# A fused attention and mixture kernel: order of the score maxima and of the units that fill two PSUM banks

## The edit

VectorE takes the two maxima of a step pair one behind the other at the even step. An evacuation stands one step behind its filling on both engines (two steps behind for the sums R on VectorE and for the key units X on ScalarE), and the weight splits come last in a step. V2 and V3 of a batch are filled at steps 0 and 2 of its own turn instead of at the end of the turn before; the other units have other steps. The routing weights are computed in a function of their own (`weigh`) two steps after RS, and the bias part GB of a batch is filled in the turn after its routing, with one more such unit (GY) in the tail. The waits of TensorE and SyncE follow these places. The GpSimd program computes the routing norm between its two halves of `split_x`.

```diff
@@ -44,18 +44,26 @@
 
 
 PROJ = ["TX", "TC", "Q0", "Q1", "L0", "L1", "X0", "X1", "X2", "X3", "V0", "V1", "V2", "V3"]
-OUT = ["R3", "WO0", "WO1"]
-RECIP = ["R0", "R1", "R2"]
-ROUTE = ["RX", "RS", "GT", "GB"]
-FIRST_AT = [("TX", 4), ("TC", 5), ("Q0", 6), ("R0", 7), ("Q1", 7), ("L0", 8), ("L1", 9), ("X0", 10), ("R1", 11), ("X1", 11),
-            ("X2", 12), ("X3", 13), ("V0", 14), ("R2", 15), ("V1", 15), ("V2", 16), ("V3", 17)]
-MID_AT = [("R3", 1), ("WO0", 2), ("WO1", 4), ("TX", 5), ("TC", 6), ("Q0", 7), ("R0", 7), ("Q1", 8), ("L0", 8), ("L1", 9),
-          ("X0", 9), ("RX", 10), ("X1", 10), ("R1", 11), ("RS", 11), ("X2", 12), ("X3", 13), ("GT", 14), ("V0", 15),
-          ("R2", 15), ("V1", 16), ("GB", 16), ("V2", 17), ("V3", 17)]
-LS_AT = [MID_AT[0], MID_AT[1], ("LS", 3)] + MID_AT[2:]
-LAST_AT = [("R3", 1), ("WO0", 2), ("LS", 3), ("WO1", 4), ("R0", 7), ("RX", 9), ("R1", 11), ("RS", 12), ("GT", 14), ("R2", 15), ("GB", 16)]
-START_AT = [(u, 0) for u in PROJ]
-TAIL_AT = [(u, 0) for u in OUT + ["LS"] + ROUTE + ["LZ"]]
+VALUES = [("V2", 0), ("V3", 2)]
+NEXT = [("TX", 6), ("TC", 7), ("Q0", 8), ("Q1", 9), ("L0", 10), ("L1", 11), ("X0", 12), ("X1", 13), ("X2", 14), ("X3", 15),
+        ("V0", 16), ("V1", 17)]
+SUMS = [("R0", 7), ("R1", 11), ("R2", 15)]
+OUT_AT = [("R3", 1), ("WO0", 4), ("WO1", 5)]
+ROUTE_AT = [("RX", 12), ("RS", 14), ("GT", 17)]
+LATE_ROUTE_AT = [("RX", 10), ("RS", 12), ("GT", 16)]
+LISTED_AT = [("LS", 3), ("GB", 3)]
+
+
+def in_order(*plans):
+    return sorted(sum(plans, []), key=lambda unit: unit[1])
+
+
+START_AT = [(u, 0) for u in PROJ if u not in ("V2", "V3")]
+FIRST_AT = in_order(VALUES, NEXT, SUMS)
+SECOND_AT = in_order(VALUES, OUT_AT, NEXT, SUMS, ROUTE_AT)
+MID_AT = in_order(VALUES, LISTED_AT, OUT_AT, NEXT, SUMS, ROUTE_AT)
+LAST_AT = in_order(VALUES, LISTED_AT, OUT_AT, SUMS, LATE_ROUTE_AT)
+TAIL_AT = [(u, 0) for u in ("R3", "LS", "GB", "WO0", "WO1", "RX", "RS", "GT", "GY", "LZ")]
 SB = 3
 PB = 3
 LAST_STEP = STEPS + 3
...
-    plans = [START_AT, FIRST_AT, MID_AT] + [LS_AT] * (B - 3) + [LAST_AT, TAIL_AT]
+    plans = [START_AT, FIRST_AT, SECOND_AT] + [MID_AT] * (B - 3) + [LAST_AT, TAIL_AT]
...
+def values_of(t, u):
+
+    return t.parity if u in ("V2", "V3") else 1 - t.parity
...
             sp.wait_ge(pv_done, STEPS // 2 * (B - 1))
-            for n in range(2):
-                sp.wait_ge(unit_freed[n], last_turn().freed_before(n))
-            sp.wait_ge(kx_lo, IC * B)
             for i, e in enumerate((E - 3, E - 2)):
+                if e == E - 2:
+                    sp.wait_ge(unit_filled, last_turn().nth("V3"))
...
-                    split_x(2 * t.b + 3)
+                    split_x(2 * t.b + 3, 0)
                     norm_route(2 * t.b + 2)
+                    split_x(2 * t.b + 3, 1)
                     split_kx(t.b + 1, 1 - t.parity)
...
@@ -603,7 +621,7 @@
                                          ACT.Copy, scale=SK / (SX * SW)).then_inc(ql_hi, 1)
                     return
                 elif u[0] == "V":
-                    last = nc.scalar.activation(v[nxt][:, int(u[1]), :], bank[:], ACT.Copy, scale=1.0 / (SX * SW))
+                    last = nc.scalar.activation(v[values_of(t, u)][:, int(u[1]), :], bank[:], ACT.Copy, scale=1.0 / (SX * SW))
                 elif u[0] == "R" and u[1].isdigit():
                     nc.scalar.activation(oT[:, int(u[1])], bank[:, 0:N], ACT.Copy).then_inc(unit_freed[t.bank(u)], 1)
                     return
@@ -618,6 +636,10 @@
                                 else 16 * (2 * e + n // 2 + 1))
                 else:
                     act.wait_ge(whole_loaded[e - (E - 3)], 32)
+                if e == E // 2 and n == 0:
+                    act.wait_ge(xhat_ready, B)
+                if e == E - 3 and n == 0:
+                    act.wait_ge(unit_filled, last_turn().nth("V3"))
                 if isinstance(e, int) and e >= E - 2:
                     act.wait_ge(whole_split, 4 * (e - (E - 3)))
                 act.sem_inc(split_passed, 1)
@@ -630,8 +652,6 @@
 
             def turn(t):
                 for s in range(LAST_STEP):
-                    for e, n in splits_due(t, s):
-                        split_hi(e, n)
                     if 2 <= s < STEPS + 2:
                         i = s - 2
                         act.wait_ge(pt_filled, STEPS * t.b + i + 1)
@@ -644,11 +664,13 @@
                         act.wait_ge(negmax_ready, STEPS * t.b + s + 1)
                         nc.scalar.activation(p[:, s % PB], psS[s % SB][:], ACT.Exp, bias=negmax[:, s:s + 1],
                                              accum_out=rowsum[:, t.parity, q, hh:hh + 1]).then_inc(exp_done, 1)
-
-                    for u in [u for u in t.due(s - 1) if u[0] == "X"] + [u for u in t.due(s) if u[0] != "X"]:
+                    if t.has_prev and s == t.at["RS"] + 2:
+                        exp_gap(t)
+
+                    for u in [u for u in t.due(s - 2) if u[0] == "X"] + [u for u in t.due(s - 1) if u[0] != "X"]:
                         evacuate(t, u)
-                        if u == "RS":
-                            exp_gap(t)
+                    for e, n in splits_due(t, s):
+                        split_hi(e, n)
...
-            act.wait_ge(pv_done, STEPS // 2 * (B - 1))
-            for n in range(2):
-                act.wait_ge(unit_freed[n], last_turn().freed_before(n))
...
@@ -787,17 +806,23 @@
                 V.tensor_tensor(gap[:], top[:, :, 1], top[:, :, 0], ALU.subtract).then_inc(gap_ready, 1)
                 dve.drain()
                 V.tensor_copy(idxf[:], idx[:, :, 0:TOPK])
+                dve.drain()
+                flat = [P, QT * TOPK, E]
+                V.tensor_tensor(pick[:], iota.unsqueeze(1).to_broadcast(flat),
+                                idxf[:].rearrange("p q k -> p (q k)").unsqueeze(2).to_broadcast(flat), ALU.is_equal)
+                dve.drain()
+                picks = pick[:].rearrange("p (q k) e -> p q k e", k=TOPK)
+                V.tensor_tensor(chosen[:], picks[:, :, 0, :], picks[:, :, 1, :], ALU.add)
+
+            def weigh(t):
+
                 dve.wait_ge(egap_ready, t.b)
                 V.tensor_scalar(den[:], egap[:], 1.0, None, ALU.add)
                 dve.drain()
                 flat = [P, QT * TOPK, E]
                 V.reciprocal(w12[:, :, 0], den[:])
-                V.tensor_tensor(pick[:], iota.unsqueeze(1).to_broadcast(flat),
-                                idxf[:].rearrange("p q k -> p (q k)").unsqueeze(2).to_broadcast(flat), ALU.is_equal)
                 dve.drain()
                 V.tensor_tensor(w12[:, :, 1], egap[:], w12[:, :, 0], ALU.mult)
-                picks = pick[:].rearrange("p (q k) e -> p q k e", k=TOPK)
-                V.tensor_tensor(chosen[:], picks[:, :, 0, :], picks[:, :, 1, :], ALU.add)
                 dve.drain()
                 V.tensor_tensor(gk[:], pick[:], w12[:].rearrange("p q k -> p (q k)").unsqueeze(2).to_broadcast(flat), ALU.mult)
                 V.tensor_copy(w_all[:, bass.ds(QT * (t.b - 1), QT), :], w12[:])
...
-                elif u == "GB":
-                    tiles = x_all[:, bass.ds(QT * (t.b - 1), QT), :]
+                elif u in ("GB", "GY"):
+                    tiles = x_all[:, bass.ds(QT * (t.b - 2 + (u == "GY")), QT), :]
                     freed(t, u, V.tensor_tensor(tiles, bank[:].rearrange("p (q d) -> p q d", q=QT), tiles, ALU.add))
...
@@ -888,26 +913,31 @@
 
             def turn(t, nth_in, nth_route):
                 for s in range(LAST_STEP):
-                    if s < STEPS:
-                        dve.wait_ge(s_filled, STEPS * t.b + s + 1)
-                        V.tensor_reduce(negmax[:, s:s + 1], psS[s % SB][:], AX.X, ALU.max,
-                                        negate=True).then_inc(negmax_ready, 1)
-                    for e, n in splits_due(t, s):
-                        split_lo(e, n)
-                    if t.has_next and s == 2:
+                    if s < STEPS and s % 2 == 0:
+                        for i in (s, s + 1):
+                            dve.wait_ge(s_filled, STEPS * t.b + i + 1)
+                            V.tensor_reduce(negmax[:, i:i + 1], psS[i % SB][:], AX.X, ALU.max,
+                                            negate=True).then_inc(negmax_ready, 1)
+                    if t.has_next and s == 1:
                         stats_in(t.b + 1)
                     if t.has_next and s == 4:
                         xhat_in(t.b + 1, nth_in)
-                    if s >= 5 and (s - 5) % 4 == 0:
-                        invert_sums(t, (s - 5) // 4)
-                    for u in t.due(s):
+                    for u in [u for u in t.due(s - 2) if u in ("R0", "R1", "R2", "R3")]:
                         evacuate(t, u)
-                    if t.has_prev and s == 5:
+                    for u in [u for u in t.due(s - 1) if u not in ("R0", "R1", "R2", "R3")]:
+                        evacuate(t, u)
+                    if s >= 6 and (s - 6) % 4 == 0:
+                        invert_sums(t, (s - 6) // 4)
```

(52 more changed lines are left out.)

## The program it belongs to

```python
def setup_inputs(seed=0): ...   # x, ctx: (8, 256, 256) f32; Wq (256,512), Wkv (256,1024), Wo (512,256)
                                # W1 (8,256,1024), W2 (8,1024,256), Wr (256,8)

def _L0_xattn_ref(x, latents, ...):            # x is ctx_1024, latents is layernorm(x)
    xn = layer_norm(x, gamma_x, beta_x)
    ln = layer_norm(latents, gamma_l, beta_l)
    q = ln @ Wq
    k_x, v_x = split(xn @ Wkv)                 # 8 heads of 64
    k_l, v_l = split(ln @ Wkv)
    k_x = rope_rotate_k(k_x)
    k = jnp.concatenate([k_x, k_l], axis=2)    # 512 keys per batch
    v = jnp.concatenate([v_x, v_l], axis=2)
    sim = jnp.einsum('bhid,bhjd->bhij', q * scale, k)
    attn = jax.nn.softmax(sim, axis=-1)
    return (attn @ v) @ Wo

def _L0_ffn_ref(x, W1, b1, W2, b2, Wr, br):    # x is layernorm(x)
    scores = xf @ Wr + br
    _, top_idx = jax.lax.top_k(scores, 2)
    router_weights = softmax(where(chosen, scores, -inf))
    h = gelu(einsum('td,edp->etp', xf, W1) + b1)
    y = einsum('etp,epd->etd', h, W2) + b2
    return einsum('te,etd->td', router_weights, y)

x = x + _L0_xattn_ref(ctx_1024, _layernorm(x), ...)
x = x + _L0_ffn_ref(_layernorm(x), ...)
```

## The kernel as it stood

| | |
|---|---|
| median of 3 runs | 797.51 us (796.48 to 800.06) |
| profiled execution, its own time | 799.13 us |
| its span in the profile | 797.3 us |
| granted TensorE clock, mean | 0.939 |
| busy, PE / PEld | 637.4 us (80%) / 489.8 us (61%) |
| busy, DVE / ACT / POOL | 481.3 us (60%) / 416.5 us (52%) / 149.7 us (19%) |
| PE busy in 220 to 280 us (in the attention part) | 49.39 us of 60 |
| PE busy in 460 to 800 us | 268.38 us of 340 |

### One profiled run, no edit

How to read it: one execution, slowest core, us unless ns; L and a number is a source line. 1 busy time by engine, 2 the same in 40 slices (tenths; PEclk the granted TensorE clock), 3 DMA queues, 4 the chain that set the end, 5 groups by cost and what they waited for, 6 DMA issues and landing times.

```text
span 797.3 us, 18293 instructions
## 1 busy us (share of the span) xinstructions
PE 637.4 (80%) x6327; PEld 489.8 (61%) x6328; DVE 481.3 (60%) x1171; ACT 416.5 (52%) x1028; POOL 149.7 (19%) x204
## 2 busy tenths in 40 slices
PE   1969878798698788788788786453999999999960
PEld 1547556366366456456456454343999999999950
DVE  4456467366566566566665668744766666666635
ACT  3376565365364374464465477401656555555536
POOL 2120121020020020021011000002333333333320
PEclk9999999799999999999999999665999999999995
DMA  8311010002001002002002072100111111111118
GB/s 287 121 32 49 1 64 5 0 2 67 2 1 67 1 1 68 1 2 67 1 1 67 28 258 73 53 14 28 40 46 53 39 53 46 46 53 41 51 34 316
DMA packets 28421, 43.39 MB, mean 54 GB/s; under 512 B 3832, under 2 KB 21056, under 8 KB 28352
## 3 DMA queue, kind: packets, MB, share of 16 engines
q1 hardware_dynamic: 23168, 31.69, 12.0%
q0 software_dynamic: 3840, 10.49, 4.1%
q10 hardware_dynamic: 1360, 0.53, 0.2%
HBM read 33.40 MB, written 9.44 MB: 54 GB/s over the span
## 4 chain that ended last, share of the span: by engine, by line
issue 57%; PE 27%; POOLq 9%; DMA 2%; ACT 2%; DVE 2%; DVEq 0%; SPq 0%; POOL 0%; ACTq 0%
PE psO L1230 13%; PE psS L1218 10%; PE psT L1218 3%; POOLq L512 3%; POOLq L488 2%; ACT weights L718 2%; POOLq L505 1%; PE proj L1206 1%; POOLq L518 1%; DMA yrows<-early,yids 1%; POOLq L491 1%; DMA tables<-in_tables 1%; DMA weights<-yrows 0%; POOLq L486 0%; DMA early<-xrows,wcol 0%
## 5 line engine op out<-in xcount | busy, mean ns | idle before, releaser
L1061 PE MATMUL proj<-weights 128*128 128x256 f16 (+1 forms) x960 | 149.3, 309 | 38.5 <-ACT early L606 10.2
L645 ACT ACTIVATE early<-psS,negmax 128x512 f32<-128x512 f32 x128 | 87.9, 687 | 119.0 <-DVE negmax L893 118.9
L1061 PEld LDWEIGHTS proj<-weights 128*128 128x128 f16 x960 | 93.3, 101 | 79.0 <-issue 15.8
L1230 PE MATMUL psO<-weights,early 128*128 x936 | 108.6, 273 | 0.4 <-DVE early L1030 0.4
L641 ACT ACTIVATE early<-psT 128x512 f32<-128x512 f32 x128 | 76.3, 596 | 60.4 <-PE psT L1164 58.1
L893 DVE TENSOR_REDUCE negmax<-psS 128x1 f32<-128x512 f32 x128 | 85.8, 680 | 34.7 <-PE psS L1155 34.7
L1164 PE MATMUL psT<-tables,early 128*128 128x128 f32 x512 | 82.6, 285 | 22.6 <-ACT early L641 22.6
L1230 PEld LDWEIGHTS psO<-weights,early 128*128 128x128 f16 x936 | 88.1, 98 | 11.3 <-issue 0.9
L1164 PEld LDWEIGHTS psT<-tables,early 128*128 128x128 f32 x512 | 57.6, 143 | 55.0 <-issue 46.8
L693 ACT ACTIVATE early<-psS,b1cur 128x128 f32<-128x128 f32 x236 | 67.2, 369 | 39.5 <-PE psS L1218 39.4
L1218 PE MATMUL psS<-early 128*128 128x128 f16 x1416 | 87.1, 221 | 0.0
(11 more groups left out here) (158 smaller groups left out, 902.8 us busy)
## 6 DMA issues: line engine op xcount, KB each, us to landing
stage<-in_W SPq DMA_DIRECT2D x24, 512.0 KB, 4.0
weights<-in_W SPq DMA_DIRECT2D x4, 1024.0 KB, 6.8
weights<-yrows SPq DMA_DIRECT2D x8, 512.0 KB, 6.9
xrows<-xhl SPq DMA_DIRECT2D x8, 256.0 KB, 2.3
out<-x_all SPq DMA_DIRECT2D x8, 256.0 KB, 3.5
x_all<-in_x SPq DMA_DIRECT2D x1, 1792.0 KB, 10.3
weights<-in_ctx SPq DMA_DIRECT2D x1, 1792.0 KB, 14.8
weights<-in_Wkv SPq DMA_DIRECT2D x2, 512.0 KB, 6.4
```

The costliest lines, as they stand in the source:

```text
L645: nc.scalar.activation(p[:, s % PB], psS[s % SB][:], ACT.Exp, bias=negmax[:, s:s + 1], accum_out=rowsum[:, t.parity, q, hh:hh + 1]).then_i ...
L1061: last = mm(out, left[:, a, c], right[:, b, c], start=(n == 0 and c == 0), stop=(n == 2 and c == KC - 1))
L1230: last = mm(psY[i], hs[i][:, xs, c, :], weights[:, bass.ds(base + (ws * FC + c) * D, D)], start=(n == 0 and c == 0), stop=(n == 2 and c == ...
```

## On the chip

Slower: a run takes 5.7% more time than it did.

| | before | after |
|---|---|---|
| median | 798.78 us (796.48 to 800.21, 4 runs) | 843.72 us (839.44 to 850.22, 4 runs) |
| ratio to before | | 1.0572 (95% interval 1.0498 to 1.0647) |
| span of the profiled execution | 797.3 us | 848.3 us |
| mean granted TensorE clock | 0.939 | 0.889 |
| PE busy / instructions | 637.4 us / 6327 | 673.0 us / 6327 |

The kernel became slower by 5.7%. In the profiled executions the span grew by 51.0 us. In them TensorE's 6327 instructions were busy 35.6 us longer, so 15.4 us are more idle time and the larger part is the same products taking longer. The profiled execution of the changed kernel is the slowest of its four: its granted clock is 0.889, that of the other three, of 839.4 to 844.2 us, is 0.903 to 0.914. So the split holds for this execution and puts the share of the longer products high.

The account below looks back on a forecast made before the run. The prediction took the attention part to be bound by the order of TensorE's own program. Saving 2.6 us in each of 6.5 batches is 17 us: 797.5 - 17 - 2.5 + 2 = 780 us, range 762 to 802.

Parts of the forecast that it names:

- The waits for banks shrink by a third, since most steps hold one unit.: Attention part: of 6.3 us per batch waiting ahead of projection products and transposed sums, a third goes, 2.1 us.
- The rival: each bank is held a step longer, 812 us.: Attention part: later evacuation holds a bank one step longer, 2 us more per batch, 812 us; chance of slower 0.15.
- ScalarE's wait for maxima is little felt, so pairing the maxima gives 0.5 us a batch.: Attention part: ScalarE waits 118.9 us for negated maxima, TensorE feels little of it, so 0.5 us per batch goes.
- The value units leave the start and the tail gets one unit more, 2.5 and 2 us.: Start: V2 and V3 leave the path, 2.5 us less; tail unit GY and the moved place search, 2 us more.

## Review

### Why the prediction was wrong

The main cause of the slower time is that ScalarE empties a bank one step behind the step in which TensorE fills it. With this alone undone the changed kernel took 793.8 us instead of 843.7; with the lag undone on ScalarE and VectorE it took 797.0 us. The kernel before, with the lag added on both engines (not for the sums) and the inversion of the sums put behind the evacuations of its step, took 876.1 us (865.8 at its shortest) instead of 797.0.

1. **"The waits for banks shrink by a third, since most steps hold one unit."** This step failed. The waits ahead of the projection products and of the transposed sums were to fall from 6.3 to 4.2 us a batch. They rose to about 10.2 (57.0 us in 360 us, or 5.6 batches). The sum costed the new steps of the units and left out the place of ScalarE's evacuation in ScalarE's own program. An evacuation one step behind stands behind the next step's copy of the transposed probabilities, and that copy waits for TensorE. With two banks, the second unit of a step needs the bank that ScalarE has not yet reached, and TensorE's next transposes stand behind that unit. Each engine waits for the other in turn: ScalarE's wait ahead of the copy rose from 60.4 to 195.1 us, and it is 85.3 us with only ScalarE's lag taken out. One stretch, from the filling of TX to that of Q0, takes 10.0 us in the changed kernel and 5.6 us with ScalarE's place put back. Over 360 us of the attention part TensorE's waits ahead of the transposed sums rose from 7.4 to 22.2 us, those ahead of the projection products from 31.6 to 34.8 us, with fewer products in the stretch. With ScalarE's place put back the two are 34.7 us in 6.3 batches, 5.5 a batch, so even then less went than the third that was forecast. The reason given for it was thin: in a middle turn seven steps still hold two units, where the old plan has eight.

2. **"The rival: each bank is held a step longer, 812 us."** The direction was named, and it is what happened, but the prediction gave slower 0.15 and priced it by a guess of 2 us a batch. The attention part grew by 49.8 us, 6.2 us a batch. Besides the waits, the price left out that TensorE works at a lower clock after it has paused. In the two profiled executions the span grew by 51.0 us, and 35.6 of them are the same 6327 instructions being busy for longer (ends of products are modelled in the profile, so this split is rough, and this execution of the changed kernel had the lowest clock of four, 0.889 for 0.903 to 0.914). Not all of this belongs to ScalarE's lag. With ScalarE's place put back the span is 56.7 us shorter, and of that 36.0 us are idle time of TensorE and 20.7 us busy time; its mean clock there is 0.910, still below the 0.939 of the kernel before. Windows of one turn of the changed kernel show the pauses and the clock: us, busy time (instructions) of PE, PEld, DVE, ACT and POOL, granted clock, share of DMA, GB/s:

```profile
224.00:232.00 8.00, 4.84 (x31) 2.35 (x28) 6.75 (x24) 4.39 (x11) 1.79 (x5) 1.00 0.00 0
232.00:240.00 8.00, 6.79 (x32) 4.08 (x33) 3.66 (x8) 2.13 (x6) 0.89 (x2) 0.58 0.00 0
240.00:248.00 8.00, 7.84 (x58) 5.81 (x56) 3.77 (x8) 4.32 (x9) 0.00 (x0) 0.99 0.01 2
248.00:256.00 8.00, 4.37 (x29) 2.37 (x28) 2.17 (x6) 4.79 (x11) 2.05 (x3) 0.79 0.00 0
```

   TensorE is busy 4.84 of 8 us, and in the next 8 us its granted clock is 0.58, a mean between its two levels (1.2 and 2.4 GHz) and near the lower. It is busy 4.37 of 8 us from 248 to 256, with a clock of 0.79, and there six score products take 1.46 us; six of them take 0.82 us in a stretch at full clock. In 160 to 400 us the mean granted clock fell from 0.97 to 0.90. The Trainium skill, page "TensorE: Matmul & The Clock Gate", section "A second HAM failure mode: psum-queue depth-cycling", describes a kernel whose TensorE pauses between groups while it cycles through PSUM banks and loses throughput to a clock that falls and recovers. This case's trace agrees that the clock falls after such pauses, with 0.90 for 0.97; with ScalarE's place put back it is 0.92.

3. **"ScalarE's wait for maxima is little felt, so pairing the maxima gives 0.5 us a batch."** It is a gain, as forecast, but the size was off by a factor of eight. With only the paired maxima the kernel took 771.4 us, 3.3% less than before, and the attention part 4.0 us less per batch. ScalarE's wait for maxima halved from 118.9 to 58.4 us, and in 360 us TensorE's wait ahead of the projection products fell from 31.6 to 12.7 us; the 19.0 us of it that had ended with ScalarE's copies of value units are gone. My reading, not tested by itself, is that a later exponential also holds back the evacuations behind it in ScalarE's program, and those hold TensorE. TensorE's waits that end with an exponential, on which the forecast rested, do not show that.

4. **"The value units leave the start and the tail gets one unit more, 2.5 and 2 us."** The first maximum came at 35.9 us for 39.4, so the start gained 3.5 us, 1.0 more than forecast. From the start of the last maximum to the end it is 297.6 us for 292.9, so 4.7 us were lost there for 2 forecast; it is 297.6 us as well with only the paired maxima, so the added unit is not shown to be the reason. Neither could weigh against 49.8 us.

The new steps of the units have no gain that could be found. Without any lag, and with paired maxima, they give 797.0 us, and the old steps with paired maxima 771.4 us. With the inversion of the sums moved ahead and part of the place search behind the next turn's first maxima it was 791.7 us. So some 20 to 26 us of the paired maxima's gain go somewhere in the new plan; moving the place search in the changed kernel (849.0 us) shows only that the search at the turn boundary is not what limits the changed kernel. The profiles tell in part where they go. With the old steps and paired maxima the span is 769.5 us and TensorE is busy 629.0 us of it. With the new steps and ScalarE's place put back the two are 791.6 and 652.3 us, so all of the difference is the same instructions being busy for longer; in 160 to 400 us the mean clock is 0.92 there for 0.98. With the lag undone on both engines it is rather more than half, 14.6 of 25.7 us. Around a turn's end, with ScalarE's place put back (columns as above):

```profile
256.00:260.00 4.00, 1.05 (x5) 0.30 (x3) 3.67 (x15) 0.88 (x3) 0.00 (x0) 0.91 0.00 0
260.00:264.00 4.00, 3.96 (x14) 1.76 (x15) 3.16 (x11) 2.59 (x7) 1.72 (x5) 0.50 0.00 0
```

TensorE is busy 1.05 of 4 us while VectorE is busy 3.67, and then works 4 us at the lower of its two levels. Which of the new steps brings such pauses was not isolated, and stays open. Whether a third bank would make the lag harmless was not tried: that would take another layout of the kernel's eight PSUM tiles.

### What to carry to other kernels

An evacuation's place is judged in the evacuating engine's own order: read what stands ahead of it there, and what that waits for. If it is work of the engine that needs the bank, moving the evacuation behind it couples the two engines and each idles in turn; with two banks, only one filling can go on meanwhile. Such a change should be timed in its parts, since here a gain of 3.3% and a larger loss were in the same change.

### What the runs showed that was not expected

- In the changed kernel the lag costs on one engine only. With ScalarE's place put back and VectorE's lag kept, it took 793.8 us; with both put back, 797.0 us.
- Two kernels can take almost the same time and spend it differently: with ScalarE's place put back TensorE was busy 652.3 us at a mean granted clock of 0.910, in the kernel before 637.4 us at 0.939, and the spans were 791.6 and 797.3 us.
- Removing a wait that TensorE feels in every turn (8.6 us in 360 us, for the inverted sums) left the changed kernel at 849.0 us, for 843.7.
